# A layer of attention and experts: P*V of a group in two steps, and a new order of all steps

**Profile.** One profiled execution on the slowest core, in us unless ns is written; L12 is line 12 of the kernel. 1 busy time (PEld: TensorE's weight loads), 2 busy tenths in 40 slices (PEclk: granted clock), 3 DMA queues, 4 the chain that ended last, 5 costly groups with the idle time before them and its releaser, 6 DMA issues.

```text
span 176.7 us, 3158 instructions
## 1 busy us (share of the span) xinstructions
PE 161.5 (91%) x1187; PEld 106.9 (61%) x1187; DVE 120.3 (68%) x246; ACT 79.0 (45%) x124; POOL 77.8 (44%) x121
## 2 busy tenths in 40 slices
PE   7699999888889999999889999999999699999960
PEld 2343677554555555675457655688796476778950
DVE  6625999899686787969858624454951566768384
ACT  2025131666777677893288586350135121322100
POOL 6853971058694458996431914640520020030011
PEclk9999999999999999999999999999999999999998
DMA  4999630314659300000000000000000000000033
GB/s 94 368 419 365 249 114 4 121 61 92 213 204 303 101 6 4 0 4 1 3 0 5 3 0 0 4 0 0 6 0 0 0 0 4 0 0 0 0 119 119
DMA packets 4765, 13.17 MB, mean 75 GB/s; under 512 B 784, under 2 KB 1040, under 8 KB 4752
## 3 DMA queue, kind: packets, MB, share of 16 engines
q0 software_dynamic: 2144, 7.87, 13.2%
q1 hardware_dynamic: 2176, 4.33, 6.8%
q10 hardware_dynamic: 432, 0.79, 1.3%
HBM read 5.51 MB, written 1.05 MB: 37 GB/s over the span
## 4 chain that ended last, share of the span: by engine, by line
PE 76%; DVE 11%; DMA 6%; ACT 3%; issue 2%; POOL 0%; DVEq 0%; SPq 0%
PE unit L862 18%; PE unit L892 10%; PE bank L788 8%; PE unit L740 6%; PE unit L772 5%; PE bank L722 4%; PE bank L709 4%; PE unit L709 4%; DVE mx L565 3%; DMA stack<-nm_lo 3%; PE bank L813 3%; DMA early<-wqk_dram 3%; PE bank L873 3%; PE unit L751 2%; PE bank L862 2%
## 5 line engine op out<-in xcount | busy, mean ns | idle before, releaser
L565 DVE TENSOR_REDUCE mx<-unit 128x2 f32<-128x1024 f32 (+3 forms) x56 | 48.8, 912 | 8.2 <-PE unit L751 8.0
L862 PE MATMUL unit<-stack,qk 128*128 128x512 f32 x126 | 35.1, 407 | 1.6 <-DVE early L645 1.4
L447 ACT ACTIVATE pt<-unit 128x1024 f32<-128x1024 f32 x32 | 31.9, 1025 | 6.1 <-PE unit L772 6.1
L365 POOL TENSOR_SCALAR_AFFINE_SELECT pt<-pt 128x512 f32<-128x512 f32 x32 | 20.4, 655 | 24.9 <-ACT pt L447 23.9
L862 PEld LDWEIGHTS unit<-stack,qk 128*128 128x128 f32 x126 | 21.9, 188 | 8.2 <-issue 4.0
L740 PE MATMUL unit<-stack 64*128 64x512 f32 (+3 forms) x128 | 18.8, 356 | 2.0 <-ACT pt L447 1.4
L358 POOL TENSOR_TENSOR rstd<-var_eps,minus_half 128x2 f32<-128x2 f32 x8 | 5.7, 717 | 31.8 <-DVE var_eps L530 31.7
L772 PE MATMUL unit<-stack 64*128 64x512 f32 (+3 forms) x128 | 18.4, 359 | 0.9 <-ACT pt L450 0.5
L788 PE MATMUL bank<-pt,vv 128*32 128x512 f32 (+3 forms) x256 | 18.9, 436 | 0.0
L892 PE MATMUL unit<-stack 128*128 128x256 f32 x120 | 16.8, 288 | 0.0
L299 POOL DMA_DIRECT2D stack<-qk x18 | 11.9, 730 | 10.6 <-ACT qk L427 5.8
(11 more groups left out here) (110 smaller groups left out, 236.0 us busy)
## 6 DMA issues: line engine op xcount, KB each, us to landing
stack<-qk POOLq DMA_DIRECT2D x12, 256.0 KB, 4.0
stack<-qk POOLq DMA_DIRECT2D x6, 512.0 KB, 4.8
early<-wgu_dram POOLq DMA_DIRECT2D x4, 384.0 KB, 4.7
x<-x_dram SPq DMA_DIRECT2D x2, 512.0 KB, 8.0
out_dram<-x SPq DMA_DIRECT2D x4, 256.0 KB, 2.2
wd_raw<-wd_dram SPq DMA_DIRECT2D x1, 768.0 KB, 9.6
early<-wqk_dram ACTq DMA_DIRECT2D x2, 256.0 KB, 5.9
early<-xT_dram SPq DMA_DIRECT2D x1, 512.0 KB, 7.6
```

What stands on the lines that cost most here:

```text
L365: nc.gpsimd.affine_select(out=v, in_=v, compare_op=ALU.is_ge, fill=0.0, base=0, pattern=[[0, QH], [1, P]], channel_multiplier=-1).then_inc ...
L447: nc.scalar.activation(p[:, :, u % 2, PT_AT[u]:PT_AT[u] + 512], scores[:, :, :], ACT.Exp, scale=SCALE).then_inc(done["EX"], 1)
L565: last = nc.vector.tensor_reduce(to, src, axis=AX.X, op=ALU.max)
L862: last = nc.tensor.matmul(dst[:, :], w[:, k, col:col + P], x1T[:, part, b, k, :], start=(k == 0 and w is gu_lo), stop=(k == KC - 1 and w i ...
```

**Old kernel.**

| | us |
|---|---|
| three timed executions | 179.83, 181.42, 181.52 |
| median | 181.42 |
| the profiled execution, its own time | 178.43 |
| its span | 176.7 |
| TensorE busy (matmul) | 161.5 (91%) |
| VectorE busy | 120.3 (68%) |
| ScalarE busy | 79.0 (45%) |
| GpSimd busy | 77.8 (44%) |

**Computes.**

```python
scores = jnp.einsum('bhqd,bhkd->bhqk', q, k) / jnp.sqrt(jnp.asarray(hd, x.dtype))
causal = jnp.triu(jnp.ones((S, S), dtype=bool), k=1)
scores = jnp.where(causal, -jnp.inf, scores)
attn = jax.nn.softmax(scores, axis=-1)
out = jnp.einsum('bhqk,bhkd->bhqd', attn, v)
...
x = _layernorm(x + attention(x) @ Wp.T)
logits = x @ router_w.T
w, sel = jax.lax.top_k(softmax(logits), 2)
...
h = jax.nn.silu(g) * u
y = jnp.einsum('eti,ehi->eth', h, down_w)
out = jnp.einsum('eth,te->th', y, coeff)
x = _layernorm(x + out)
```

**Patch.** P*V of a group becomes two steps: PV.g.0 takes blocks 0, 1 and 3 and waits for the first three masks, PV.g.1 takes block 2 and waits for the fourth. EX of the group after next and OC now wait for PV.g.1. YR.1.0 stands four chunk steps earlier in the list, and all other steps are listed in a new order, with new score banks for S1 and S2 and new banks for some projections.

```diff
+PV_STEPS = [range(0, 3), range(3, NT)]
...
-PJ.0.0 PJ.0.2 PJ.0.3 PJ.0.1 PH.0.1 PJ.0.4 PH.0.0 PL.0.0 FI.0.0 PJ.1.4 PL.0.1 FI.0.1 PJ.1.0 FI.0.2
-PJ.1.1 FI.1.0 FI.1.1 PJ.1.5 FI.1.2 PJ.0.6 PH.1.2 PH.1.0 PL.1.2 PJ.0.5 PL.1.0 PJ.0.7 PH.0.2 PL.0.2
-PJ.1.2 PH.0.3 PL.0.3 FI.2.0 S1.0.0 FI.2.1 S1.0.1 MX.0.0 S1.0.2 FI.2.2 PJ.1.3 ZS.0.0 MX.0.1 VP.1.0
...
-DN.4.0 GA.5.0 GG.6.0 RL.1.0 GG.6.1 LC.1.0 GG.7.0 SG.6.0 RT.1.0 GP.5.1 RK.1.0 GG.7.1 GP.6.0 GP.6.1
-GM.5.0 TH.1.0 GG.8.0 GM.6.0 SG.7.0 DN.4.1 RW.1.0 CB.5.0 GP.7.0 HM.5.0 GP.7.1 HH.5.0 GG.8.1 GM.7.0
...
-DN.8.1 LZ.0.0 DN.9.0 DN.9.1 DN.10.0 CB.11.0 DN.10.1 HM.11.0 YR.1.0 HH.11.0 HL.11.0 LZ.0.1 DN.11.0 DN.11.1
...
+PJ.0.0 PJ.0.2 PJ.0.3 PJ.0.1 PH.0.1 PJ.0.4 PH.0.0 PL.0.0 FI.0.0 PJ.1.0 PL.0.1 FI.0.1 PJ.1.1 FI.0.2
+PJ.0.6 PH.1.0 FI.1.0 FI.1.1 PL.1.0 PJ.0.7 FI.1.2 PJ.0.5 PH.0.3 PL.0.3 VP.1.0 PH.0.2 PL.0.2 FI.2.0
+S1.0.0 FI.2.1 S1.0.1 MX.0.0 S1.0.2 FI.2.2 VP.0.0 ZS.0.0 MX.0.1 S1.0.3 VP.1.1 MX.0.2 ZS.0.1 VP.0.1
...
+HL.4.0 XT.1.0 XT.1.1 XH.1.0 DN.3.0 XH.1.1 XL.1.0 DN.3.1 XL.1.1 DN.4.0 GA.5.0 RL.1.0 GM.5.0 GG.6.0
+LC.1.0 GG.6.1 RT.1.0 SG.6.0 GP.6.0 RK.1.0 GG.7.0 GG.7.1 GP.6.1 TH.1.0 SG.7.0 RW.1.0 DN.4.1 CB.5.0
+GG.8.0 HM.5.0 GG.8.1 GM.6.0 RC.1.0 SG.8.0 GP.7.0 RD.1.0 HH.5.0 GP.7.1 HL.5.0 CB.6.0 GM.7.0 GG.9.0
...
+HL.9.0 DN.8.0 LZ.0.0 GP.11.1 CB.10.0 YR.1.0 HM.10.0 GM.11.0 HH.10.0 CB.11.0 DN.8.1 HM.11.0 DN.9.0 HL.10.0
...
-                        after(act, "PV", g - 2, 0)
+                        after(act, "PV", g - 2, 1)
...
-                    after(act, "PV", g, 0)
+                    after(act, "PV", g, 1)
...
-                    after(pe, "PM", g, NT - 1)
-                    if g == 0:
+                    after(pe, "PM", g, PV_STEPS[u][-1])
+                    if g == 0 and u == 0:
...
-                    if g % NQ == 0:
+                    if g % NQ == 0 and u == 0:
...
-                    if g >= 1:
+                    if g >= 1 and u == 0:
                         after(pe, "OC", g - 1, 0)
-                    for n, j in enumerate(PV_ORDER):
+                    for n in PV_STEPS[u]:
+                        j = PV_ORDER[n]
                         for h in range(QH):
```

More of the change, by code:

```diff
@@ L59 @@
 PLAN_TEXT = """
-PJ.0.0 PJ.0.2 PJ.0.3 PJ.0.1 PH.0.1 PJ.0.4 PH.0.0 PL.0.0 FI.0.0 PJ.1.4 PL.0.1 FI.0.1 PJ.1.0 FI.0.2
-PJ.1.1 FI.1.0 FI.1.1 PJ.1.5 FI.1.2 PJ.0.6 PH.1.2 PH.1.0 PL.1.2 PJ.0.5 PL.1.0 PJ.0.7 PH.0.2 PL.0.2
-PJ.1.2 PH.0.3 PL.0.3 FI.2.0 S1.0.0 FI.2.1 S1.0.1 MX.0.0 S1.0.2 FI.2.2 PJ.1.3 ZS.0.0 MX.0.1 VP.1.0
-PH.1.1 PL.1.1 S1.0.3 ZS.0.1 S1.0.4 MX.0.2 VP.0.0 MX.0.3 VP.1.1 ZS.0.2 VP.0.1 VC.1.0 MX.0.4 S1.1.0
-VC.0.0 S1.1.1 MX.1.0 NM.0.0 VP.0.2 NH.0.0 NE.0.0 S1.1.2 NL.0.0 MX.1.1 S1.1.3 ND.0.0 VP.0.3 MX.1.2
@@ L65 @@
[L65 to L94, removed]
@@ L95 @@
-DN.4.0 GA.5.0 GG.6.0 RL.1.0 GG.6.1 LC.1.0 GG.7.0 SG.6.0 RT.1.0 GP.5.1 RK.1.0 GG.7.1 GP.6.0 GP.6.1
-GM.5.0 TH.1.0 GG.8.0 GM.6.0 SG.7.0 DN.4.1 RW.1.0 CB.5.0 GP.7.0 HM.5.0 GP.7.1 HH.5.0 GG.8.1 GM.7.0
-HL.5.0 RC.1.0 SG.8.0 GG.9.0 RD.1.0 GP.8.0 CB.6.0 DN.5.0 HM.6.0 GP.8.1 YS.0.0 GG.9.1 CB.7.0 SG.9.0
-GG.10.0 GM.8.0 HH.6.0 GG.10.1 HM.7.0 DN.5.1 HL.6.0 HH.7.0 CB.8.0 GP.9.0 SG.10.0 HL.7.0 GP.9.1 HM.8.0
-GG.11.0 GM.9.0 DN.6.0 YS.0.1 GP.10.0 GG.11.1 RZ.0.1 CB.9.0 SG.11.0 GP.10.1 RZ.0.0 HH.8.0 DN.6.1 GM.10.0
@@ L100 @@
-DN.7.0 HM.9.0 HL.8.0 HH.9.0 GP.11.0 HL.9.0 GP.11.1 CB.10.0 DN.7.1 HM.10.0 DN.8.0 GM.11.0 HH.10.0 HL.10.0
-DN.8.1 LZ.0.0 DN.9.0 DN.9.1 DN.10.0 CB.11.0 DN.10.1 HM.11.0 YR.1.0 HH.11.0 HL.11.0 LZ.0.1 DN.11.0 DN.11.1
-OU.0.1 YS.1.0 OU.0.0 YS.1.1 RZ.1.0 LZ.1.0 RZ.1.1 LZ.1.1 OU.1.0 OU.1.1
+PJ.0.0 PJ.0.2 PJ.0.3 PJ.0.1 PH.0.1 PJ.0.4 PH.0.0 PL.0.0 FI.0.0 PJ.1.0 PL.0.1 FI.0.1 PJ.1.1 FI.0.2
+PJ.0.6 PH.1.0 FI.1.0 FI.1.1 PL.1.0 PJ.0.7 FI.1.2 PJ.0.5 PH.0.3 PL.0.3 VP.1.0 PH.0.2 PL.0.2 FI.2.0
+S1.0.0 FI.2.1 S1.0.1 MX.0.0 S1.0.2 FI.2.2 VP.0.0 ZS.0.0 MX.0.1 S1.0.3 VP.1.1 MX.0.2 ZS.0.1 VP.0.1
@@ new lines @@
+VC.1.0 MX.0.3 S1.0.4 VC.0.0 S1.1.0 ZS.0.2 PJ.1.4 MX.0.4 PJ.1.5 MX.1.0 NM.0.0 S1.1.1 NH.0.0 PH.1.2
+NL.0.0 NE.0.0 S1.1.2 MX.1.1 VP.1.2 ND.0.0 VP.1.3 MX.1.2 S1.1.3 VC.1.1 PL.1.2 S1.1.4 PJ.1.2 MX.1.3
+PJ.1.3 MX.1.4 S1.2.0 PH.1.1 S2.0.0 VP.0.2 PL.1.1 FI.3.0 EX.0.0 KO.0.0 MX.2.0 NM.1.0 S1.2.1 NH.1.0
+NE.1.0 S1.2.2 NL.1.0 S2.0.1 MX.2.1 PJ.1.6 EX.0.1 ND.1.0 PJ.1.7 MX.2.2 S1.2.3 PH.1.3 S2.0.2 PL.1.3
+S2.0.3 EX.0.2 VP.0.3 MX.2.3 EX.0.3 FI.3.1 S1.2.4 PM.0.0 S2.0.4 MX.2.4 VC.0.1 S1.3.0 LG.0.0 EX.0.4
+PM.0.1 MX.3.0 NM.2.0 S2.1.0 PM.0.2 NH.2.0 S1.3.1 NE.2.0 EX.1.0 PM.0.3 MX.3.1 S1.3.2 FI.3.2 S2.1.1
@@ new lines @@
+FI.4.0 EX.1.1 NL.2.0 S2.1.2 LG.0.1 PV.0.0 MX.3.2 ND.2.0 EX.1.2 PM.1.0 ZS.0.3 GH.0.0 S2.1.3 S1.3.3
+EX.1.3 PV.0.1 MX.3.3 S2.1.4 OC.0.0 PM.1.1 S1.3.4 EX.1.4 FI.4.1 S2.2.0 MX.3.4 OT.0.0 LG.0.2 EX.2.0
+S1.4.0 PM.1.2 ON.0.0 S1.4.1 FI.4.2 S2.2.1 MX.4.0 NM.3.0 PM.1.3 PV.1.0 NH.3.0 GH.0.1 FI.5.0 NE.3.0
+EX.2.1 NL.3.0 FI.5.1 MX.4.1 ND.3.0 S2.2.2 GH.0.2 PM.2.0 S1.4.2 EX.2.2 FI.5.2 S2.2.3 MX.4.2 PV.1.1
+LG.0.3 GH.0.3 S1.4.3 EX.2.3 S1.4.4 MX.4.3 OC.1.0 S2.2.4 PM.2.1 EX.2.4 OT.1.0 GL.0.0 MX.4.4 S1.5.0
+PM.2.2 GH.0.4 S2.3.0 MX.5.0 GL.0.1 S2.3.1 EX.3.0 PV.2.0 PM.2.3 GH.0.5 ON.1.0 GL.0.2 EX.3.1 S2.3.2
@@ new lines @@
+S1.5.1 PM.3.0 EX.3.2 NM.4.0 MX.5.1 S1.5.2 GL.0.3 NH.4.0 S2.3.3 NE.4.0 EX.3.3 MX.5.2 S1.5.3 PV.2.1
+PM.3.1 S1.5.4 OC.2.0 NL.4.0 MX.5.3 PM.3.2 ND.4.0 S2.3.4 OT.2.0 EX.3.4 PV.3.0 MX.5.4 GH.0.6 PM.3.3
+GH.0.7 GL.0.4 ON.2.0 PV.3.1 NM.5.0 OC.3.0 S2.4.0 NH.5.0 S1.6.0 EX.4.0 NL.5.0 NE.5.0 S2.4.1 MX.6.0
+OT.3.0 EX.4.1 S2.4.2 ND.5.0 ON.3.0 S1.6.1 EX.4.2 S2.4.3 PM.4.0 MX.6.1 OTR.0.0 S1.6.2 OA.0.0 EX.4.3
+OTR.0.1 MX.6.2 S2.4.4 OA.0.1 PM.4.1 S1.6.3 GH.0.8 Y.0.0 MX.6.3 GH.0.9 EX.4.4 Y.0.1 GH.0.10 S2.5.0
+YA.0.0 S2.5.1 EX.5.0 S1.6.4 YT.0.0 Y.0.2 EX.5.1 Y.0.3 MX.6.4 RS.0.0 S2.5.2 GL.0.5 YA.0.1 S1.7.0
@@ new lines @@
+EX.5.2 S2.5.3 PM.4.2 MX.7.0 NM.6.0 PM.4.3 PV.4.0 EX.5.3 GL.0.6 YT.0.1 NH.6.0 NE.6.0 PV.4.1 LN.0.0
+RS.0.1 S1.7.1 OC.4.0 S1.7.2 PM.5.0 NL.6.0 S2.5.4 LN.0.1 ND.6.0 OT.4.0 PM.5.1 EX.5.4 GL.0.7 ON.4.0
+WH.0.0 PM.5.2 WH.0.1 MX.7.1 XT.0.0 WL.0.0 PV.5.0 XH.0.0 PM.5.3 XL.0.0 GL.0.8 MX.7.2 XT.0.1 GL.0.9
+S2.6.0 XH.0.1 GL.0.10 S1.7.3 EX.6.0 XL.0.1 PV.5.1 S1.7.4 MX.7.3 GH.0.11 S2.6.1 GL.0.11 RL.0.0 EX.6.1
+MX.7.4 PM.6.0 GG.0.0 LC.0.0 WL.0.1 RT.0.0 S2.6.2 RK.0.0 GG.0.1 EX.6.2 S2.6.3 SG.0.0 S2.6.4 GP.0.0
+GA.0.0 TH.0.0 WH.0.2 NM.7.0 GP.0.1 WL.0.2 NH.7.0 EX.6.3 NL.7.0 NE.7.0 GG.1.0 GM.0.0 GG.1.1 PM.6.1
@@ new lines @@
+RW.0.0 ND.7.0 GP.1.0 PM.6.2 SG.1.0 GP.1.1 WH.0.3 GA.1.0 OC.5.0 WL.0.3 RC.0.0 GM.1.0 GG.2.0 RD.0.0
+GG.2.1 GP.2.0 SG.2.0 GP.2.1 EX.6.4 OT.5.0 S2.7.0 PM.6.3 ON.5.0 S2.7.1 EX.7.0 PV.6.0 GA.2.0 WH.0.4
+GM.2.0 WH.0.5 PV.6.1 GG.3.0 OC.6.0 EX.7.1 GG.3.1 OT.6.0 SG.3.0 PM.7.0 GP.3.0 ON.6.0 WL.0.4 S2.7.2
+GA.3.0 S2.7.3 EX.7.2 CB.0.0 GP.3.1 HM.0.0 EX.7.3 S2.7.4 CB.1.0 EX.7.4 GG.4.0 PM.7.1 HM.1.0 PM.7.2
+GG.4.1 HH.0.0 PM.7.3 CB.2.0 PV.7.0 SG.4.0 HL.0.0 GA.4.0 GM.3.0 WL.0.5 PV.7.1 HM.2.0 GG.5.0 OC.7.0
+HH.1.0 OT.7.0 GP.4.0 HL.1.0 ON.7.0 GP.4.1 OTR.1.0 DN.0.0 OA.1.0 CB.3.0 OTR.1.1 HM.3.0 DN.0.1 OA.1.1
@@ new lines @@
+GM.4.0 HH.2.0 Y.1.0 HH.3.0 HL.2.0 Y.1.1 Y.1.2 YA.1.0 HL.3.0 Y.1.3 YT.1.0 GG.5.1 YA.1.1 RS.1.0
+DN.1.0 YT.1.1 GP.5.0 GP.5.1 LN.1.0 RS.1.1 CB.4.0 DN.1.1 HM.4.0 DN.2.0 LN.1.1 HH.4.0 DN.2.1 SG.5.0
+HL.4.0 XT.1.0 XT.1.1 XH.1.0 DN.3.0 XH.1.1 XL.1.0 DN.3.1 XL.1.1 DN.4.0 GA.5.0 RL.1.0 GM.5.0 GG.6.0
+LC.1.0 GG.6.1 RT.1.0 SG.6.0 GP.6.0 RK.1.0 GG.7.0 GG.7.1 GP.6.1 TH.1.0 SG.7.0 RW.1.0 DN.4.1 CB.5.0
+GG.8.0 HM.5.0 GG.8.1 GM.6.0 RC.1.0 SG.8.0 GP.7.0 RD.1.0 HH.5.0 GP.7.1 HL.5.0 CB.6.0 GM.7.0 GG.9.0
+HM.6.0 GP.8.0 GG.9.1 GP.8.1 SG.9.0 GG.10.0 HH.6.0 GM.8.0 CB.7.0 DN.5.0 HM.7.0 GP.9.0 HL.6.0 HH.7.0
@@ L103 @@
+GG.10.1 HL.7.0 DN.6.0 YS.0.0 CB.8.0 GP.9.1 GG.11.0 GM.9.0 RZ.0.0 DN.5.1 HM.8.0 GP.10.0 YS.0.1 HH.8.0
+DN.6.1 SG.10.0 GP.10.1 RZ.0.1 CB.9.0 GM.10.0 DN.7.0 HL.8.0 GG.11.1 HM.9.0 GP.11.0 HH.9.0 DN.7.1 SG.11.0
+HL.9.0 DN.8.0 LZ.0.0 GP.11.1 CB.10.0 YR.1.0 HM.10.0 GM.11.0 HH.10.0 CB.11.0 DN.8.1 HM.11.0 DN.9.0 HL.10.0
+HH.11.0 HL.11.0 DN.9.1 LZ.0.1 DN.10.0 DN.10.1 OU.0.1 OU.0.0 DN.11.0 DN.11.1 YS.1.0 YS.1.1 RZ.1.0 LZ.1.0
+RZ.1.1 LZ.1.1 OU.1.0 OU.1.1
 """
@@ L129 @@
 SCORES = [s for s in PLAN if s[0] in ("S1", "S2")]
-UNIT_TEXT = "01201201201201201201020120012012102102012012010210210120120120120120120101010101"
+UNIT_TEXT = "01201201201202101210210210120120120210210121021012021021021012012012201201010101"
 UNIT_OF = {s: int(n) for s, n in zip(SCORES, UNIT_TEXT)}
@@ L133 @@
 LAST_ON_2 = [s for s in SCORES if UNIT_OF[s] == 2][-1]
-ON_BANK_6 = [('PJ', 1, 0), ('VP', 1, 0), ('VP', 0, 2), ('PJ', 1, 6), ('OTR', 1, 1), ('Y', 1, 2), ('XT', 1, 1)]
+ON_BANK_6 = [('VP', 1, 0), ('PJ', 1, 4), ('VP', 0, 2), ('OTR', 1, 1), ('Y', 1, 2), ('XT', 1, 1)]
 READER = {"PJ": "PL", "VP": "VC", "NM": "NL", "OT": "ON", "OTR": "OA", "Y": "YA", "XT": "XL", "RL": "LC", "RT": "RK", "RC": "RD", "CB": "HM"}
```

**After the run.** The edit cost 1.9% of the run time.

| | before | after |
|---|---|---|
| executions, us | 179.83, 181.42, 181.52, 181.68 | 181.79, 182.75, 183.35, 183.76 |
| median, us | 181.47 | 183.05 |
| the profiled execution, its own time, us | 178.43 | 182.75 |
| its span, us | 176.7 | 181.0 |
| TensorE busy, us | 161.5 | 164.0 |

The kernel became slower: the ratio after to before is 1.0191, with a 95% interval from 1.0132 to 1.0249. The ratio leaves out executions more than 1.5% above the fastest of their kernel, as three of the four of before are, so it is larger than that of the medians, 183.05 / 181.47 = 1.009.

A forecast was written before the change was run, and what follows sets the result against it. The prediction took TensorE to bound the kernel. Its terms, +2.1 us early wait, -1.2 us router's wait and -3.0 us between 30 and 96 us, sum to -2.1 us, so 181.42 becomes about 179.3 us, range 176.8 to 182.0.

The forecast's parts named there:

- TensorE sets the end, and 4.59 us between 30 and 96 us are all there is to win: From 30 to 96 us TensorE is busy 61.41 of 66.00 us; a better order can win only 4.59 us there.
- About 3 of those 4.59 us come back: Between 30 and 96 us, filler and the first P*V step win back about 3 us of TensorE's waiting, an estimate.
- The split is filler for gaps: In P*V, 24 of a group's 32 matmuls, some 1.7 of 2.29 us, can run early while TensorE waits for scores.
- the eight extra starts: P*V steps added by the split; only the way to a slower kernel charged them, some 0.15 us each, 1.2 us together.
- The first S1 waits 2.1 us: At the start, TensorE arrives about 2.15 us sooner but the DMA holds S1 until 17.37 us: about 2.1 us new waiting.
- The fills are issued as before: DMA fills of the score stacks keep their issue times, so the first S1 cannot start sooner; no size of its own.
- The router's wait gives 1.2 us: Between 130 and 140 us, GM.5 goes ahead of the second batch's router, winning 1.2 of 1.57 us of waiting.
- The earlier copy of the residual gives nothing: It only moves matmuls inside a stretch without gaps, and was given no gain.
- The strongest way to the other side, 183.5 us,: Early wait paid in full, score waits unchanged, extra P*V starts cost, only router's 1.2 us won; slower by over 1%: 0.20.

**Why the prediction was wrong.**

The prediction gave 179.3 us, between 176.8 and 182.0, and faster as the likeliest outcome; the kernel took 183.05 us, and was slower than before.

The main cause of the measured outcome: on GpSimd the new list puts a weight step (GL.0.0, the first low part of the gate weights) ahead of two masks of group 2. That step overwrites q and k, so it waits for the last fill of the score stacks; GpSimd runs its steps in order, stood still for 3.81 us, and TensorE stood 3.21 us at the P*V of group 2. The granted clock then fell to 0.50 for some 3.4 us, another 1.7 us. With only that step and its successor moved behind the masks the kernel took 177.92 us in place of 183.05, the clock there stayed at 1.00, and it was 1.25% faster than before (0.59 to 1.90%) where the change as made was 1.9% slower. The kernel before took 180.36 us when the 177.92 us were measured and 181.47 us when the 183.05 were, so the two times compare best by these ratios. The other way round, with the weight step alone moved ahead of the same two masks in the old list, TensorE stood 2.29 us at the same P*V and the kernel took 186.74 us against 180.36, part of it from a slower start. In the trace of the changed kernel a mask whose input was done at 55.67 us began at 60.87 us, behind the waiting step. The Trainium skill, page "TensorE: Matmul & The Clock Gate", section "Architectural detail: the array is 16× 32×32, not 1× 128×128", calls the queues of ScalarE and VectorE strictly first in, first out, and GpSimd's so for each of its Q7 cores. The trace agrees in so far as GpSimd as a whole kept that order.

Point by point:

- **TensorE sets the end, and 4.59 us between 30 and 96 us are all there is to win.** As a bound on the gain it holds. What failed is that behind the first S1 the reordering was counted only as a winner of waits: the sum had no term for a wait that the new order makes on another engine and hands on to TensorE, and none for the granted clock behind it. What GpSimd would wait for in the new list was not weighed. Its 3.81 us of standing still became 3.21 us of TensorE's and 1.7 us of clock. This is the step that decided the outcome.
- **About 3 of those 4.59 us come back.** With the weight step and its successor moved behind the masks 2.0 us came back (2.58 us of idle time left). As made, the stretch lacked 6.21 us.
- **The split is filler for gaps.** It held: with the weight step moved, P*V in one step at the place of the second one took 183.51 us against 177.92. The first 24 matmuls took 1.93 us, where three quarters of 2.29 us, 1.7, had been reckoned. The cost of the eight extra starts, nothing in the sum and 0.15 us each in its way to a slower kernel, was 0.8 us in all, 0.1 each.
- **The first S1 waits 2.1 us, since it waited for its DMA until 17.37 us already.** Mis-sized twice: it waited 1.13 us and began at 16.75 us, sooner than before. TensorE came there 1.72 us sooner and not 2.15, counted from its first projection, since the v projection that entered takes 0.86 us, not 0.43. And 17.37 us was not shown to be a landing time: the trace of the kernel before has a weight load waiting for the DMA, but the matmuls of a projection ran until 17.44 us. With the weight step moved, in an execution in which the first projections were slower, the first S1 began at 17.45 us, just as close to the end of the projections ahead of it, at 17.53 us, with no wait of TensorE at all.
- **The fills are issued as before.** True of the first, not of the last: it was issued at 53.67 us in place of 51.61, behind the 6.0 us in which GpSimd makes the router's constants, earlier in the new list. With these constants alone put back to their old place it was issued at 51.79 us and landed 2.25 us sooner, but the kernel still took 182.75 us.
- **The router's wait gives 1.2 us.** TensorE is full from 130 to 150 us, so all of the 1.57 us that it lacked there is back. A new wait of 0.57 us, for the first batch's router, stands at 104 us.
- **The earlier copy of the residual gives nothing.** No stretch shows anything for it; it was not tried alone.
- **The strongest way to the other side, 183.5 us,** came near the measured time by luck, on another road: it counted on an early wait of 2.1 us, score waits that keep their length and 1.2 us of extra starts, and named neither GpSimd nor the clock.

Taken without the one misplaced step, the change is worth 180.36 - 177.92 = 2.4 us, close to the 2.1 us of the sum, but partly by luck: a smaller early wait made up for fewer idle microseconds won back and for extra starts that the sum had at nothing.

**What to carry to other kernels.**

When an order of steps is changed, read the new order engine by engine, and for every step that waits for a DMA ask what stands behind it in the same queue and who waits for that: an engine that is busy for 44% of the span can stop the one that sets the end. A wait on TensorE can cost more than its length, so read the granted clock behind it and the durations of the same matmuls. Where a weight load is shown as waiting for a DMA while matmuls before it are still running, its start does not give the landing time.

**What the runs showed of the hardware.**

- The clock loss varied more than the gap before it. After 3.21 us of standing still TensorE ran at a granted clock of 0.50 for about 3.4 us; after 2.29 us, in the old order with the weight step moved, from 64 to 70 us; after 1.37 and 1.23 us close together, in the changed kernel with the router's constants put back, for about 3.4 us. With several gaps of up to 1.4 us spread out between 50 and 100 us, in the changed kernel with the weight step moved and P*V in one step, it stayed at 1.00. The Trainium skill, page "TensorE: Matmul & The Clock Gate", section "What's actually happening", describes half and full rate as the two states of a gate that TensorE's own activity opens; the 0.50 and 1.00 of these traces agree.
- The start of an execution is not fixed. The first ten projection matmuls took 4.56, 6.32, 6.43 or 7.44 us from one profiled execution to another, with weight loads of 0.34 us in place of 0.19 us in the slow part, while the granted clock is recorded as 1.00 throughout. The difference is up to 2.9 us, more than the 2.4 us that this change brings with the weight step moved. The Trainium skill, page "TensorE: Matmul & The Clock Gate", section "Seeing it yourself", warns that the records of the gate were not always to be trusted. Here the slow part shows in the durations and not in the recorded clock.
